# Seeding the accumulator three steps ahead from a table of ScalarE's own, with VectorE's look-up at the head of its step

### What is the reference?

```python
selected_W = W[cat_ids]; selected_b = b[cat_ids]
z = einsum('bsd,bdh->bsh', x, selected_W) + selected_b[:, None, :]
a_scale = max(abs(z), axis=-1, keepdims=True) + EPS
a_quant = round(clip(z / a_scale * 127, -128, 127))
w_scale = mean(abs(weight)) + EPS
w_quant = clip(round(weight / w_scale), -1, 1)
out = x + einsum('bsi,oi->bso', a_quant, w_quant) * (w_scale * a_scale / 127)
```

### Which lines change?

ScalarE gets a small table of its own (`act_table`), one row for each of its steps with the seed's place, the new flag and W's place, filled by two copies from PSUM behind the splits of the first W; it reads one row at the head of its step, where it read twice from the shared table. The seed is made three steps ahead in place of two and stands first in the step, behind a wait for the rounding that last read its bank. TensorE reopens the last bank only when ScalarE's table is filled. VectorE reads its table row at the head of its step.

```diff
-    X_AHEAD, SEED_AHEAD, T_BEHIND, Y_BEHIND, STORE_BEHIND = 2, 2, 2, 3, 4
+    X_AHEAD, SEED_AHEAD, T_BEHIND, Y_BEHIND, STORE_BEHIND = 2, 3, 2, 3, 4
...
+            pool.memset(act_table[:, :, :], 0).then_inc(consts_done, 1)
...
-                    act.wait_ge(banks_opened, COND_BANKS)
+                    act.wait_ge(banks_opened, COND_BANKS - 1)
                     act.wait_ge(bias0_loaded, 16)
                     seed(0, 0)
             act.wait_ge(table_done, 1)
+            table_ps = cond_ps[COND_BANKS - 1][0:1, :].rearrange("a (b c) -> a b c", c=CAT_COLUMNS)
+            act.activation(act_table[:, HI_AHEAD - SEED_AHEAD:HI_AHEAD - SEED_AHEAD + B, SEED_OFFSET], table_ps[:, :, BIAS_OFFSET],
+                           ACT.Copy).then_inc(act_table_done, 1)
+            act.activation(act_table[:, 0:B, HI_NEW:HI_OFFSET + 1], table_ps[:, :, NEW:W_OFFSET + 1],
+                           ACT.Copy).then_inc(act_table_done, 1)
+            act.wait_ge(act_table_done, 2)
             for step in range(1, HI_AHEAD):
-                new, offset = w_slot(act, step)
-                if step < SEED_AHEAD:
-                    bias_offset = bias_slot(step)
+                bias_offset, new, offset = act_row(step)
                 split_high(new, offset, step, step)
-                if step < SEED_AHEAD:
-                    act.wait_ge(w_loaded[step], 32)
-                    seed(bias_offset, step)
+                if step > HI_AHEAD - SEED_AHEAD:
+                    act.wait_ge(w_loaded[step - 1], 32)
+                    seed(bias_offset, step - 1)
...
             def body(r0, u, first, last):
                 r = r0 + u
+                if not last or u + SEED_AHEAD < U:
+                    bias_offset, new, offset = act_row(r + HI_AHEAD)
+                    n = (u + SEED_AHEAD) % U
+                    act.wait_ge(w_loaded[n], w_landed(r + SEED_AHEAD, n))
+                    if first and (u + SEED_AHEAD) == COND_BANKS - 1:
+                        act.wait_ge(banks_opened, COND_BANKS)
+                    if not first or u + SEED_AHEAD >= COND_BANKS:
+                        act.wait_ge(a_rounded_done, r + SEED_AHEAD - COND_BANKS + 1)
+                    seed(bias_offset, n)
...
-                if not last or u + SEED_AHEAD < U:
-                    bias_offset = bias_slot(r + SEED_AHEAD)
-                    n = (u + SEED_AHEAD) % U
-                    act.wait_ge(w_loaded[n], w_landed(r + SEED_AHEAD, n))
-                    seed(bias_offset, n)
                 if not last or u + HI_AHEAD < U:
-                    new, offset = w_slot(act, r + HI_AHEAD)
                     split_high(new, offset, r + HI_AHEAD, (u + HI_AHEAD) % U)
...
             # VectorE
                 s = u % STAT_RING
+                if not last or u + LO_AHEAD < U:
+                    new, offset = w_slot(dve, r + LO_AHEAD)
                 dve.wait_ge(cond_mm_done, r + 1)
...
                 if not last or u + LO_AHEAD < U:
-                    new, offset = w_slot(dve, r + LO_AHEAD)
                     split_low(new, offset, r + LO_AHEAD)
...
             # TensorE, at the start
             pe.wait_ge(table_done, 1)
+            pe.wait_ge(act_table_done, 2)
             open_bank(COND_BANKS - 1)
```

More of the change, by code:

```diff
@@ L23 @@
 NEW, W_OFFSET, BIAS_OFFSET, CATEGORY, XT_ELEMENT, ROWS_ELEMENT, OUT_ELEMENT, COLUMNS = 0, 1, 2, 3, 4, 5, 6, 8
+SEED_OFFSET, HI_NEW, HI_OFFSET, HI_COLUMNS = 0, 1, 2, 4
 CAT_COLUMNS = 4
@@ L96, in adaln_ffn @@
         table = sb("table", [1, B + W_AHEAD + STORE_BEHIND, COLUMNS], I32)
+        act_table = sb("act_table", [1, B + HI_AHEAD, HI_COLUMNS], I32)
         ffn_raw = sb("ffn_raw", [P, KH * O])
@@ L135, in adaln_ffn @@
         table_done = sem("table_done")
+        act_table_done = sem("act_table_done")
         elements_done = sem("elements_done")
@@ L306, in _ @@
             pool.memset(table[:, :, :], 0).then_inc(consts_done, 1)
-            pool.wait_ge(consts_done, 7)
+            pool.memset(act_table[:, :, :], 0).then_inc(consts_done, 1)
+            pool.wait_ge(consts_done, 8)
             pool.affine_select(out=ident[:, :], in_=ident[:, :], compare_op=ALU.is_equal, fill=0.0,
@@ L340, in _, with act_row @@
         def _(act):
-            def bias_slot(step):
-                (bias_offset,) = row_of(act, step, BIAS_OFFSET, 1)
-                return bounded(act, bias_offset, (BIAS_RING - 1) * H)
+            def act_row(step):
+                _, (bias_offset, new, offset) = nc.values_load_multi_w_load_instructions(
+                    act_table[0:1, bass.ds(step, 1), 0:HI_OFFSET + 1].rearrange("a s c -> a (s c)"),
+                    engines=[act.engine], skip_runtime_bounds_check_because=
+                    "the table's entries are flags, and places in rings, when it is computed")
+                return (bounded(act, bias_offset, (BIAS_RING - 1) * H), bounded(act, new, 1),
+                        bounded(act, offset, (W_RING - 1) * W_FREE))
             def seed(bias_offset, n):
@@ L434, in _ @@
             begin(dve.tensor_scalar(cat_row[:, :], cat_row_i[:, :], 0.0, float(C - 1), ALU.max, ALU.min))
-            dve.wait_ge(consts_done, 8)
+            dve.wait_ge(consts_done, 9)
             done()
```

### What did one profiled run look like?

How to read it: one execution, slowest core, us unless ns; L and a number is a source line. 1 busy time by engine, 2 the same in 40 slices (tenths; PEclk the granted TensorE clock), 3 DMA queues, 4 the chain that set the end, 5 groups by cost and what they waited for, 6 DMA issues and landing times. The chain is left out here.

```text
span 537.2 us, 13884 instructions
## 1 busy us (share of the span) xinstructions
PE 508.2 (95%) x2584; PEld 356.9 (66%) x2585; DVE 386.9 (72%) x652; ACT 343.2 (64%) x502; POOL 280.2 (52%) x396
## 2 busy tenths in 40 slices
PE   4799999999999999999999998999989999999996
PEld 1567677766776666677677675677756677777773
DVE  3686774878667867876876867867888768667754
ACT  3476665766676667756756675765857676666652
POOL 3696455445655364545556354565456555546440
PEclk9999999999999999999999999999999999999999
DMA  5799889999999999999989799988999999899943
GB/s 170 251 382 375 283 277 317 389 343 322 322 348 362 375 325 387 344 298 369 340 290 322 291 362 393 358 294 286 415 345 361 317 375 337 270 328 317 342 153 130
DMA packets 71729, 172.76 MB, mean 322 GB/s; under 512 B 8097, under 2 KB 8225, under 8 KB 64801
## 3 DMA queue, kind: packets, MB, share of 16 engines
q1 hardware_dynamic: 71712, 172.59, 90.5%
HBM read 139.00 MB, written 33.55 MB: 321 GB/s over the span
## 5 line engine op out<-in xcount | busy, mean ns | idle before, releaser
L620 PE MATMUL ps_cond<-sb_w_hi,sb_xT_hi 128*128 x512 | 221.9, 433 | 16.7 <-ACT ps_cond L346 10.7
L622 PE MATMUL ps_cond<-sb_w_hi,sb_xT_lo 128*128 x512 | 200.3, 391 | 0.0
L621 PE MATMUL ps_cond<-sb_w_lo,sb_xT_hi 128*128 x512 | 199.2, 389 | 0.0
L487 DVE TENSOR_TENSOR sb_w_lo<-sb_w_raw,sb_w_hi x106 | 156.2, 1512 | 28.8 <-issue 22.0
L317 POOL TENSOR_TENSOR sb_xT_lo<-sb_xT_raw,sb_xT_hi 128x512 fp32r<-128x512 f32 x128 | 165.5, 1293 | 10.9
L406 ACT ACTIVATE sb_a_rounded<-ps_cond,sb_rounder,sb_a_inv 128x512 f32<-128x512 f32 x128 | 99.5, 777 | 94.8 <-DVE sb_a_inv L534 91.7
L334 POOL TENSOR_SCALAR sb_y_scale<-sb_absmax,sb_w_step 128x1 f32<-128x1 f32 x128 | 40.9, 320 | 219.1 <-DVE sb_absmax L528 208.7
L528 DVE TENSOR_REDUCE sb_absmax<-ps_cond 128x1 f32<-128x512 f32 x128 | 87.9, 686 | 93.1 <-PE ps_cond L622 81.9
L620 PEld LDWEIGHTS ps_cond<-sb_w_hi,sb_xT_hi 128*128 128x128 f32 x512 | 96.3, 188 | 57.9 <-issue 31.4
L588 PE MATMUL ps_y<-sb_ffnT,sb_aT 128*128 128x512 bf16 x512 | 131.5, 379 | 1.7 <-ACT sb_aT L396 1.6
L355 ACT ACTIVATE sb_w_hi<-sb_w_raw x106 | 106.4, 1052 | 20.6 <-issue 11.2
(11 more groups left out here) (69 smaller groups left out, 35.0 us busy)
## 6 DMA issues: line engine op xcount, KB each, us to landing
sb_w_raw<-cond_w SPq DMA_DIRECT2D x53, 1024.0 KB, 6.6
sb_xT_raw<-x_t SPq DMA_DIRECT2D x128, 256.0 KB, 5.1
sb_x_rows<-x SPq DMA_DIRECT2D x128, 256.0 KB, 5.1
out<-sb_x_rows SPq DMA_DIRECT2D x128, 256.0 KB, 4.8
sb_bias<-cond_b SPq DMA_DIRECT2D x54, 256.0 KB, 7.6
sb_ffn_raw<-ffn_t SPq DMA_DIRECT2D x1, 1024.0 KB, 6.9
sb_w_raw<-cond_w SPq DMA_DIRECT2D x4, 256.0 KB, 7.2
sb_cat_row_i<-itok SPq DMA_DIRECT2D x1, 64.0 KB, 3.6
```

Of the source, the lines that this page charges most:

```text
L487: dve.tensor_tensor(w_lo[:, bass.ds(at, PIECE)], w_raw[:, bass.ds(at, PIECE)], w_hi[:, bass.ds(at, PIECE)].bitcast(F32), ALU.subtract).the ...
L620: pe.matmul(ps_cond, x_hi_k, w_hi_k, start=False, stop=False, skip_group_check=True)
L621: pe.matmul(ps_cond, x_hi_k, w_lo_k, start=False, stop=False, skip_group_check=True)
L622: last_mm = pe.matmul(ps_cond, x_lo_k, w_hi_k, start=False, stop=(k == KD - 1), skip_group_check=True)
```

### What were the times without the change?

| what | before |
|---|---|
| time, median of 3 | 538.88 us (538.79 to 540.0) |
| the profiled execution: time / span | 539.01 us / 537.2 us |
| TensorE (PE) busy | 508.2 us, 95% |
| VectorE (DVE) / ScalarE (ACT) / GpSimd (POOL) busy | 386.9 / 343.2 / 280.2 us |
| DMA engines' busy share | 90.5% on the main queue, 322 GB/s mean |
| W splits of ScalarE (L355), of VectorE (L487) | 106 pieces of 1052 ns, 106 of 1512 ns |
| the seed (L346) / the rounding (L406) / the move of aT (L396) | 596 / 777 / 589 ns |
| starts of the matmuls of a first product in an unhindered step | 0.23 us apart |

### Did it help?

Faster: a run takes 1.1% less time than it did.

| | before | changed |
|---|---|---|
| time, median of 4 | 538.84 us (537.9 to 540.0) | 532.72 us (531.3 to 535.04) |
| ratio, 95% interval | | 0.989 (0.9844 to 0.9935) |
| the profiled execution: time / span | 539.01 / 537.2 us | 531.3 / 529.5 us |
| TensorE from the first transposes to those behind the last first product | 26.08 to 528.06: 502.0 us | 29.41 to 520.38: 491.0 us |
| of that over 3.85 us a step (125 steps) | 20.7 us, 26 steps over by more than 0.1 | 9.7 us, 16 steps |

The change is faster by 1.1%, 6.1 us by the medians and 7.7 us between the two profiled executions. The last two lines of the table split those 7.7 us: 3.3 us lost at the start (29.41 against 26.08) and 11.0 us gained behind it. The step lengths are read from the timeline as distances between the starts of successive groups of transposes.

The account below looks back on a forecast made before the run. TensorE was taken to bound the kernel in the steady part. From 538.9 us, 9.5 us of waits gained and 4.0 us lost at the start gave 533.4 us, between 529 and 538.

Parts of the forecast that it names:

- The seed's dependency: TensorE's steady part: with the seed hanging on the rounding one step earlier, most of its 10.7 us of waits should go.
- the term of 9.5 us: Steady part: of 11.5 us of TensorE's shown waits for the seed and W's low half, 9.5 us are gained.
- The look-ups: ScalarE's W split starts earlier without 1.25 us in issue; VectorE's look-up hides in its wait for the product; no separate gain.
- Waits that come back: Steady part: TensorE may wait for the moved aT, as the seed now stands ahead of it; about 2 us.
- The start: TensorE's last bank opens at 18.2 instead of 12.28 us, behind ScalarE's table copies; this costs 4.0 us.
- Not made up later, as nothing waits there: Behind the start: none of the 4.0 us lost there comes back, since nothing waits there.

### Why was the prediction right in its time, and where a step missed?

**Main cause.** The kernel is faster because the bias seed of a PSUM bank is made one step earlier. Before, it was made two steps ahead, behind ScalarE's rounding, and so hung on VectorE's scale of the same step; TensorE waited for it 10.7 us in 14 waits, and in 11 of them (9.4 us) a W split of VectorE had made the scale late. In the changed kernel 0.4 us of it is left. With nothing changed but the seed's lead, from two steps to three in its old place, the wait fell to 1.0 us and the kernel was 1.4% faster (ratio 0.9857, 0.9824 to 0.989); the whole change, which pays some 3 us at its start, was 1.1% faster (0.989, 0.9844 to 0.9935). With only the look-ups moved and the seed left, the wait stayed at 11.1 us and the kernel was 0.8% faster. Between 40 and 510 us the steps of the changed kernel run 9.6 us less over 3.85 us than before; with the seed alone moved it was 7.6 us (at the head of the step) and 6.2 us (in its old place). So by these single executions the seed makes most of the steady gain, and not all of it.

**The seed's dependency (foretold: most of the waits go).** Right. 9.5 us were forecast for the steady part, of 11.5 us of waits for the seed and for W's low half; the stretch behind the start became 11.0 us shorter between the two profiled executions, and by the medians (6.1 us gained in all, with 3.3 us lost at the start) some 9.4 us, an estimate.

**Reading the waits as the price (the term of 9.5 us).** The sum came out about right, but shown waits are too low a price for a stall. From 50 to 500 us the kernel before shows waits of 13.1 us in all, 1.6 us of them for other things than the seed and W's low half, but its steps ran 20.0 us over the 3.85 us of an unhindered one. One step shows it: transposes at 181.33 and then at 186.42, 1.24 us over, for a shown wait of 0.97 us. A matmul's shown duration is 0.39 us where the next starts 0.23 us behind it, so a wait begins on paper later than TensorE's stream has stopped. From 50 to 490 us the changed kernel's excess is 10.1 us, and 6.5 us are shown as waits. That the time came out so near the forecast is in part luck: the gain was priced by shown waits, the look-ups were given no price of their own, and part of the start's loss came back.

**The look-ups (foretold: they leave exposed places, and that helps beside the seed).** Half right, and this is the step with the least behind it. VectorE's idle time before its W splits fell from 28.8 to 0.9 us, but its splits grew by 24.4 us, and GpSimd's low splits of x by 44.1 us. The two groups in the kernel before:

```profile
L487 DVE TENSOR_TENSOR sb_w_lo<-sb_w_raw,sb_w_hi x106 | 156.2, 1512 | 28.8 <-issue 22.0
L317 POOL TENSOR_TENSOR sb_xT_lo<-sb_xT_raw,sb_xT_hi 128x512 fp32r<-128x512 f32 x128 | 165.5, 1293 | 10.9
```

and in the changed kernel:

```profile
L322 POOL TENSOR_TENSOR sb_xT_lo<-sb_xT_raw,sb_xT_hi 128x512 fp32r<-128x512 f32 x128 | 209.6, 1637 | 10.9
...
L503 DVE TENSOR_TENSOR sb_w_lo<-sb_w_raw,sb_w_hi x106 | 180.6, 1745 | 0.9 <-ACT sb_w_hi L364 0.9
```

VectorE's busy time and idle time together were 185.0 us and are 181.5 us: of 27.9 us of idle time removed, 24.4 came back as longer splits. With VectorE's look-up alone moved the same two means are 1760 and 1624 ns; with it put back in the changed kernel they are 1569 and 1333. So the look-up's place sets this, not the seed. Alone it made the kernel 0.8% faster (0.9923, 0.9883 to 0.9962). Beside the seed's move it isn't resolved: 0.9919 (0.9868 to 0.9969) without it and 0.989 (0.9844 to 0.9935) with it. That fits one wait that two cures share, the late scale that made a late seed; it was argued from these runs and not shown by itself. All the look-ups together may be worth more: with ScalarE's table copied early, which takes the start's loss away, the whole change was 1.9% faster (0.9811, 0.9773 to 0.9848), and the seed's move alone 1.2% and 1.4%. The intervals still overlap, and ScalarE's own table was never run beside the moved seed alone.

**Waits that come back (foretold: about 2 us, for the moved aT).** Right in kind and size for aT, with 2.5 us. Not foretold: the wait for W's low half grew from 0.8 to 2.1 us. The place at the head of the step isn't needed for the gain, as the kernel with the seed three steps ahead in its old place shows, though there the aT wait is 6.9 us; whether one place is better isn't resolved (0.9881, 0.9821 to 0.9941 at the head, 0.9857 in the old place).

**The start (foretold: 4.0 us, not made up later).** The mechanism was right: TensorE's last bank is reopened only behind ScalarE's two table copies, which stood behind four splits of the first W, at 17.88 instead of 12.28 us. The second product began 3.5 us later (23.97 against 20.50), and with the copies moved up behind the first split the time was 3.1 us lower, 529.58 us (0.9811, 0.9773 to 0.9848, of the kernel before). The size was off by 0.5 us since the first W was split 0.4 us earlier in that execution and the first product ran less slowly than allowed for (3.27 us from its start to the second's, where 3.5 were reckoned). "Not made up later, as nothing waits there" missed: the two steps behind the first ones ran over by 1.55 us before and by 0.43 after, so 1.1 us of the loss came back, as ScalarE no longer waited for its W. Its first two W splits behind the start, timeline of 26 to 45 us, in the kernel before:

```profile
26.75 2.01 ACT L355 ACTIVATE sb_w_hi<-sb_w_raw  x2 [0.81 <-DMA sb_bias<-cond_b]
31.69 2.02 ACT L355 ACTIVATE sb_w_hi<-sb_w_raw  x2 [1.29 <-DMA sb_bias<-cond_b]
```

and in the changed kernel:

```profile
28.69 1.99 ACT L364 ACTIVATE sb_w_hi<-sb_w_raw  x2
32.78 1.99 ACT L364 ACTIVATE sb_w_hi<-sb_w_raw  x2
```

This 1.1 us is part of the 11.0, and without it the steady gain is 9.9 us, close to the 9.5 forecast.

**What holds the rest.** In the changed kernel ScalarE's splits wait 24.3 us in 23 waits for a load of W and bias (5.7 us in 6 before), and the chain that ended last runs through two such loads, of 8.34 and 8.32 us. No run here took that wait away, so what it costs is open. Repeated runs of the kernels with the moved seed spread by 2 to 7.6 us, and what differs between them wasn't traced either.

### What carries over to other kernels?

Where a cheap preparation (a seed, an opened bank) stands in an engine's queue behind work that hangs on the same step's result, give it a whole step more of lead if a bank is free: that alone brought 1.2 to 1.4% here, in a kernel whose TensorE was busy 95% of the time. Before moving setup work behind something at the start, look at who reopens a shared bank: two copies of 0.37 and 0.43 us cost 3 us by where they stood. And price a stall by the distances between matmul starts, not by the shown idle time.

### What did the runs show of the hardware?

Two element-wise operations on different engines queued for each other. The kernel before, timeline of VectorE and GpSimd, 204 to 209 us:

```profile
206.58 1.29 POOL L317 TENSOR_TENSOR sb_xT_lo<-sb_xT_raw,sb_xT_hi 128x512 fp32r<-128x512 f32 x1
207.81 2.36 DVE L487 TENSOR_TENSOR sb_w_lo<-sb_w_raw,sb_w_hi  x2 [1.25 <-issue]
```

and the changed kernel, 327 to 335 us:

```profile
330.01 3.42 DVE L503 TENSOR_TENSOR sb_w_lo<-sb_w_raw,sb_w_hi  x2
330.19 2.15 POOL L322 TENSOR_TENSOR sb_xT_lo<-sb_xT_raw,sb_xT_hi 128x512 fp32r<-128x512 f32 x1
...
333.48 0.49 PE L638 MATMUL ps_cond<-sb_w_hi,sb_xT_hi 128*128 x1 [1.32 <-DVE sb_w_lo L503]
```

Apart they take 1.29 us and 2.36 us for two. Overlapped, GpSimd's takes 2.15 and VectorE's two take 3.42, and the three end at 333.43, near the 3.65 us that they need one after another. In this place TensorE then waits 1.32 us for VectorE's split: in the rows of the kernel before, 1.25 us of "issue", the look-up's place, kept the two apart. The Trainium skill, page "SBUF — State Buffer", section "Who interferes with whom", says that a VectorE instruction with two SBUF inputs contends with a GpSimd instruction that reads SBUF, and that the pair of ports is an exclusive lock; the trace agrees, with times that add instead of sharing.

Spacer matmuls on zeros took 2.72 us for six after 5.0 us without work and 1.46 us for the same six where the gap was short. The granted clock of both stretches is given as 1.00, the 2.4 GHz level, so the record doesn't show what slowed the first ones.
